# The first images of a two-block attention kernel, in another order of work on every engine

## The chip, the cores and the metric

The kernel runs on the 8 cores of one Trainium2 chip, four images of the batch of 32 on each; nothing passes between cores. The time is the device time of one execution in microseconds, which is that of the slowest core.

## What is computed

Two attention blocks run one after the other on images of 128 channels and 32 x 32 = 1024 pixels (tokens). Both have this form, with 32 groups in the first block and 8 in the second, and with weights of their own:

```python
xn  = group_norm(x) * gamma + beta
q, k, v = Wq @ xn + bq, Wk @ xn + bk, Wv @ xn + bv
sim = q.T @ k * C ** -0.5
out = softmax(sim) @ v
x   = x + Wo @ out + bo
```

## The kernel before

The weights are folded first (`setup`, L626): G from Wq and Wk, so that scores are (G·hn)·hn, and `ext_t` from Wv and Wo with two more columns for the bias terms. A value that needs full precision is kept as a high and a low part in fp32r, and a product is three matmuls, high·high, high·low and low·high (`split_product`, L643). `hn` is the normalised image; `g` is G·hn, made in pieces called qa (tokens 0 to 127), q0 (128 to 511) and q1 (512 to 1023) for the first image, and q0 and q1 for the others; v0, v1, v2 are the values of token tiles 0 to 2, 3 to 5 and 6 to 7 (`project`, L661).

Each of the 8 images of a core (4 in each block) is a step of 8 slots, one per tile of 128 queries. In a slot PE makes a tile's scores (`scores`, six matmuls of 512 columns, L736, L737, L739), DVE takes the maximum (L985), ACT the exponential (L559), POOL or ACT divides by the sum (L428, L566), PE transposes the probabilities (L766, eight products), ACT and DVE split them (L550, L1002), and PE multiplies by the values (`products`, L645 to L647). Transposes and products of an image lie six slots behind its scores. Every engine has one in-order list, written out by hand, and waits on semaphores; nothing is moved by a scheduler.

Ahead of this lies the opening. SP (L371 to L378) loads image 0 in two halves, the vectors, the weights of block 0, image 1, the weights of block 1, and images 2 and 3. The weights of a block are one DMA of 128 x 4 x 128 values, in pieces of 512 bytes, since each matrix lies in SBUF behind two columns of padding; POOL puts bk there (L416). Block 0's statistics go DVE (`statistics`) → PE (`average` "mean", L659) → DVE → PE (`average` "var") → DVE `var_eps` (L898) → POOL `rstd` (L422) → DVE `gain` (L907) and `shift` (L909). On DVE the low part of G and its biases (`setup_g`, L849 to L854), which wait for the folded weights, stand between `var_eps` and `gain`. Then DVE, ACT and POOL normalise image 0, and PE makes qa, q0, the first half of the first scores, v0, and so on. Between these PE does products of the identity with itself (`warm`, L623), whose results nobody reads: 9, then 2, 0, 2 and 0, by the table `WARM`.

The step functions then run the opening's scores of image 0 (`opening`, L791), and from step 1 on a common loop (L824) over slots.

## Time and profile before

| | |
|---|---|
| median of 3 runs | 288.34 us (287.81 to 289.21) |
| the profiled execution's own time | 288.75 us |
| its span on the slowest core (core 2) | 287.0 us |
| spans of the other cores | 284.5 to 286.6 us |
| PE busy | 278.0 us, 97% |
| DVE busy | 222.5 us, 78% |
| ACT busy | 209.7 us, 73% |
| POOL busy | 72.3 us, 25% |

The page follows the slowest core. A span is the time from a core's first to its last instruction; the execution's own time is 1.75 us longer than the longest span. Timelines give times from the start of a core's span. PEclk is the share of TensorE's full clock that was granted; its levels are 0.5 (1.2 GHz) and 1.0 (2.4 GHz). Each fp32 matmul counts as two passes, so the row of one identity product shows x2.

### The profile page before, as it was taken

To read this page: it belongs to the slowest core of one execution; us is meant where nothing else is said; L and a number is where in the kernel's file an instruction comes from. 1 tells how busy PE (TensorE), PEld (TensorE's weight loads), DVE (VectorE), ACT (ScalarE), POOL (GpSimd) and SP (SyncE) were. 2 spreads that over 40 slices of the span, in tenths; PEclk is the share of its full clock that TensorE was granted. 3 is DMA by queue.
4 is the path that set the end of the run, shared out by engine and by line. 5 is a ranking of instruction groups with operands and counts; after the bars stand their busy time and mean duration, and the time that the engine had idled before them with its cause. 6 is when DMAs were issued, how large, how long until landed. Compare 5 with 4: busy or idle time off the path is not lost.

```text
span 287.0 us, 4357 instructions; the slowest of 8 cores (284.5 to 287.0 us)
## 1 busy us (share of the span) xinstructions
PE 278.0 (97%) x1537; PEld 234.5 (82%) x1537; DVE 222.5 (78%) x489; ACT 209.7 (73%) x350; POOL 72.3 (25%) x84
## 2 busy tenths in 40 slices
PE   6899899999999999999999999999999999999995
PEld 6787678888888888888888888888888888888883
DVE  2579869969797878977798788978888796877663
ACT  1336687788678887698867887699867887777841
POOL 4508910450026200451006400351004500111000
PEclk9579999999999999999999999999999999999999
DMA  4800000000000000000000000000100010000100
GB/s 122 244 0 3 0 0 2 1 0 2 0 2 2 0 0 0 2 0 3 1 0 2 0 0 0 2 0 2 74 1 2 0 73 0 2 0 0 76 37 37
DMA packets 2661, 5.00 MB, mean 17 GB/s; under 512 B 336, under 2 KB 1360, under 8 KB 2640
## 3 DMA queue, kind: packets, MB, share of 16 engines
q1 hardware_dynamic: 2640, 4.73, 5.0%
q8 instruction: 12, 0.20, 0.3%
q14 instruction: 9, 0.07, 0.1%
HBM read 2.63 MB, written 2.10 MB: 16 GB/s over the span
## 4 chain that ended last, share of the span: by engine, by line
PE 88%; DVE 4%; ACT 4%; DMA 2%; issue 1%; SPq 0%; DVEq 0%
PE ps_trans L766 17%; PE ps_out L645 11%; PE ps_out L647 10%; PE ps_out L646 10%; PE ps_scores L736 9%; PE ps_scores L737 9%; PE ps_scores L739 9%; PE ps_front L680 4%; DMA w_raw<-in_weights 2%; ACT probs L559 2%; DVE ps_scores L985 1%; PE ps_front L645 1%; PE ps_scores L766 1%; PE ps_front L647 1%; PE ps_front L646 1%
## 5 line engine op out<-in xcount | busy, mean ns | idle before, releaser
L550 ACT ACTIVATE probs_t_high<-ps_trans 128x512 fp32r<-128x512 f32 x120 | 65.1, 596 | 28.5 <-PE ps_trans L766 26.4
L985 DVE CUSTOM_DVE_ANT_0 ps_scores<-ps_scores,row_term 128x1024 f32<-128x1024 f32 x62 | 76.1, 1228 | 9.0 <-PE ps_scores L739 7.4
L1002 DVE TENSOR_TENSOR probs_t_low<-ps_trans,probs_t_high 128x512 fp32r<-128x512 f32 x120 | 77.1, 684 | 7.0 <-ACT probs_t_high L550 6.0
L559 ACT ACTIVATE probs<-ps_scores,neg_max 128x1024 f32<-128x1024 f32 x62 | 69.5, 1121 | 6.9 <-DVE neg_max L985 6.9
L766 PE MATMUL ps_trans<-identity,probs 128*128 128x128 f32 x480 | 62.3, 273 | 0.9 <-ACT probs L559 0.9
L766 PEld LDWEIGHTS ps_trans<-identity,probs 128*128 128x128 f32 x480 | 55.6, 140 | 8.2 <-POOL probs L428 1.3
L645 PE MATMUL ps_out<-probs_t_high,v_high 128*128 128x512 f32 x128 | 55.9, 437 | 0.0
L736 PE MATMUL ps_scores<-hn_s_high,g_high 128*128 128x512 f32 x122 | 50.1, 411 | 0.6 <-ACT probs L559 0.6
L647 PE MATMUL ps_out<-probs_t_high,v_low 128*128 128x512 f32 x128 | 50.4, 394 | 0.0
L646 PE MATMUL ps_out<-probs_t_low,v_high 128*128 128x512 f32 x128 | 50.2, 392 | 0.0
L737 PE MATMUL ps_scores<-hn_s_low,g_high 128*128 128x512 f32 x122 | 48.1, 395 | 0.0
L428 POOL TENSOR_SCALAR probs<-probs,inv_sum 128x1024 f32<-128x1024 f32 x28 | 31.5, 1127 | 54.7 <-DVE inv_sum L993 54.5
L566 ACT ACTIVATE probs<-probs,inv_sum 128x1024 f32<-128x1024 f32 x36 | 41.3, 1146 | 0.5 <-DVE inv_sum L993 0.5
L739 PE MATMUL ps_scores<-hn_s_high,g_low 128*128 128x512 f32 x122 | 37.8, 391 | 0.0
L422 POOL TENSOR_TENSOR rstd<-var_eps,minus_half 128x1 f32<-128x1 f32 x8 | 4.4, 555 | 113.5 <-DVE var_eps L898 113.5
L647 PEld LDWEIGHTS ps_out<-probs_t_high,v_low 128*128 128x128 f32 x128 | 24.0, 188 | 5.7
L736 PEld LDWEIGHTS ps_scores<-hn_s_high,g_high 128*128 128x128 f32 x122 | 23.3, 191 | 5.2 <-ACT probs L559 1.0
L645 PEld LDWEIGHTS ps_out<-probs_t_high,v_high 128*128 128x128 f32 x128 | 24.2, 189 | 3.7 <-DVE probs_t_low L1002 0.5
L739 PEld LDWEIGHTS ps_scores<-hn_s_high,g_low 128*128 128x128 f32 x122 | 22.9, 188 | 5.2
L737 PEld LDWEIGHTS ps_scores<-hn_s_low,g_high 128*128 128x128 f32 x122 | 23.1, 190 | 4.4
L646 PEld LDWEIGHTS ps_out<-probs_t_low,v_high 128*128 128x128 f32 x128 | 24.3, 190 | 2.9
L454 POOL TENSOR_TENSOR hn_s_low<-hn,hn_s_high 128x512 fp32r<-128x512 f32 x15 | 19.5, 1297 | 14.8 <-ACT hn_s_high L514 14.7
(126 smaller groups left out, 285.9 us busy)
## 6 DMA issues: line engine op xcount, KB each, us to landing
image<-in_x SPq DMA_DIRECT2D x3, 512.0 KB, 9.3
out<-result SPq DMA_DIRECT2D x3, 512.0 KB, 3.1
image<-in_x SPq DMA_DIRECT2D x2, 256.0 KB, 3.3
w_raw<-in_weights SPq DMA_DIRECT2D x2, 256.0 KB, 7.2
out<-result SPq DMA_DIRECT2D x2, 256.0 KB, 2.0
column<-in_vectors SPq DMA_DIRECT2D x1, 6.0 KB, 3.5
```

The source lines that it names most:

```text
L550: act.activation(probs_t[slot % 2][HIGH][:, part], trans_banks(slot, now)[:, part], ACT.Copy) \
L559: act.activation(probs[parity][:, tile, :], scores_banks(a, tile)[:, :], ACT.Exp, scale=-1.0, bias=neg_max[parity][:, tile:tile + 1], accu ...
L566: act.activation(probs[parity][:, tile, :], probs[parity][:, tile, :], ACT.Copy, scale=inv_sum[parity][:, tile:tile + 1]).then_inc(act_div ...
L645: pe.matmul(ps, stationary[HIGH], moving[HIGH], start=start, stop=False)
L646: pe.matmul(ps, stationary[HIGH], moving[LOW], start=False, stop=False)
L647: return pe.matmul(ps, stationary[LOW], moving[HIGH], start=False, stop=stop)
L736: pe.matmul(ps, queries[HIGH], hn_split[parity][HIGH][:, keys], start=True, stop=False)
L737: pe.matmul(ps, queries[HIGH], hn_split[parity][LOW][:, keys], start=False, stop=False)
L739: mm = pe.matmul(ps, queries[LOW], hn_split[parity][HIGH][:, keys], start=False, stop=True)
L766: mm = pe.transpose(trans_banks(slot, now)[:, at:at + P], probs[parity][:, 4 * half + j, key:key + P], identity[:, :])
L985: dve.tensor_tensor_reduce(out=banks[:, :], in0=banks[:, :], in1=row_term[parity][:, tile:tile + 1].broadcast_to([P, N]), scale=-1.0, scal ...
L1002: dve.tensor_tensor(low_part[:, part], trans_banks(slot, now)[:, part], high_part[:, part].bitcast(F32), ALU.subtract).then_inc(trans_empt ...
```

## The change

**Loads.** The padding is gone, so a row of a block's weights is contiguous. They come in two DMAs, each of 128 x 256 values: the query and key matrices first (ahead of the vectors), then the other two (behind them). Block 1's likewise. SP issues two DMAs more ahead of images 2 and 3.

**Folding.** `setup` on PE is split in `fold_scores` and `fold_values`; bk is no longer placed by POOL, and a sixth product (128x2) makes its terms. ACT makes `ext_t` in place of DVE. `WARM` is 9, 3, 1 and 6.

On PE, from the first average of image 0 on, before (L623 are the identity products, L659 the averages, L634 to L640 the folds, L645 to L647 with g_t qa and q0):

```order
L659 MATMUL ps_front<-mean_var,averager 128x1
L623 MATMUL ps_scores<-identity 128x128 x2
L659 MATMUL ps_out<-spread,averager 128x1
L634 MATMUL ps_scores<-w_raw 128x130
L635 MATMUL ps_scores<-column,w_raw 128x1
L637 MATMUL ps_scores<-w_raw 128x128
L638 MATMUL ps_scores<-column 128x1
L640 MATMUL ps_scores<-column,w_raw 128x1
L623 MATMUL ps_scores<-identity 128x128 x2
L645 MATMUL ps_front<-hn_s_high,g_t_high 128x128
L646 MATMUL ps_front<-hn_s_low,g_t_high 128x128
```

And now, in the same place (L644, L685, L653 to L666, L671 to L673; L716 is v0):

```order
L685 MATMUL ps_front<-mean_var,averager 128x1
L644 MATMUL ps_scores<-identity 128x128 x3
L685 MATMUL ps_out<-spread,averager 128x1
L644 MATMUL ps_scores<-identity 128x128
L653 MATMUL ps_scores<-w_raw 128x128
L655 MATMUL ps_scores<-column,w_raw 128x1
L656 MATMUL ps_scores<-column,w_raw 128x2
L663 MATMUL ps_scores<-w_raw 128x128
L664 MATMUL ps_scores<-column 128x1
L666 MATMUL ps_scores<-column,w_raw 128x1
L644 MATMUL ps_scores<-identity 128x128 x6
L671 MATMUL ps_front<-hn_s_high,g_t_high 128x128
```

There are three identity products between the averages in place of two, one behind them in place of none, and six ahead of qa in place of two; v0 goes ahead of q0. Behind this piece q1 of image 0 goes between the two halves of the first scores, where v0 was, and the scores of tile 1 come behind both halves.

On DVE, from `var_eps` of image 0 on, before:

```order
L898 TENSOR_SCALAR var_eps<-ps_out 128x1
L849 SCALAR_TENSOR_TENSOR g_t_low<-ps_scores,g_t_high 128x128
L852 TENSOR_SCALAR g_bias<-ps_scores 128x1
L854 COPY ext_t<-ps_scores 128x2
L907 TENSOR_TENSOR gain<-rstd,column 128x1
L909 SCALAR_TENSOR_TENSOR shift<-neg_mean,gain,column 128x1
L915 TENSOR_SCALAR hn<-image,gain,shift 128x128
L915 TENSOR_SCALAR hn<-image,gain,shift 128x384
L922 TENSOR_TENSOR hn_s_low<-hn,hn_s_high 128x128
```

And now:

```order
L953 TENSOR_SCALAR var_eps<-ps_out 128x1
L962 TENSOR_TENSOR gain<-rstd,column 128x1
L964 SCALAR_TENSOR_TENSOR shift<-neg_mean,gain,column 128x1
L908 TENSOR_SCALAR g_bias<-ps_scores 128x1
L910 COPY ext_t<-ps_scores 128x2
L970 TENSOR_SCALAR hn<-image,gain,shift 128x128
L901 SCALAR_TENSOR_TENSOR g_t_low<-ps_scores,g_t_high 128x128
L977 TENSOR_TENSOR hn_s_low<-hn,hn_s_high 128x128
L970 TENSOR_SCALAR hn<-image,gain,shift 128x384
```

`gain` and `shift` stand ahead of everything that needs the weights, and the first 128 columns of hn have their low part made before the other 384 are begun.

On POOL, from the end of image 0's normalising on, before (from the first division of probabilities):

```order
L428 TENSOR_SCALAR probs<-probs,inv_sum 128x1024
L422 TENSOR_TENSOR rstd<-var_eps,minus_half 128x1
L428 TENSOR_SCALAR probs<-probs,inv_sum 128x1024
L436 TENSOR_SCALAR hn<-image,gain,shift 128x512
L442 TENSOR_SCALAR hn_s_high<-image,gain,shift 128x512
L428 TENSOR_SCALAR probs<-probs,inv_sum 128x1024
L454 TENSOR_TENSOR hn_s_low<-hn,hn_s_high 128x512
```

And now (from image 1's `rstd`):

```order
L426 TENSOR_TENSOR rstd<-var_eps,minus_half 128x1
L440 TENSOR_SCALAR hn<-image,gain,shift 128x512
L446 TENSOR_SCALAR hn_s_high<-image,gain,shift 128x512 x2
L432 TENSOR_SCALAR probs<-probs,inv_sum 128x1024
L458 TENSOR_TENSOR hn_s_low<-hn,hn_s_high 128x512
L432 TENSOR_SCALAR probs<-probs,inv_sum 128x1024 x3
```

Image 1's `rstd` and three of its four normalising operations stand ahead of the first division.

**Order up to step 1's third slot.** The opening of each engine is one list that runs through slots 0, 1 and 2 of step 1, and the loop starts at slot 3. On PE, v0 and q0 of image 1 go around the scores of tile 6 of image 0; the scores of tile 7 go ahead of the first transposes; v1 and v2 of image 1 go before the first products; the scores of image 1's tile 0 go ahead of image 0's second transposes, and those of its tile 1 ahead of image 0's first products. From slot 3 on the order is the old one. The core of the diff:

```diff
-FIRST_FRONT = ("mean", "var", "qa", "q0", "v0")
-IN_OPENING = ((1, "mean"), (0, "q1"), (1, "var"), (0, "v1"), (0, "v2"), (1, "q0"), (1, "v0"))
-BEHIND_SCORES = {(1, 0): (1, "q1"), (1, 1): (1, "v1")}
+IN_OPENING = ((0, "qa"), (0, "v0"), (0, "q0"), (0, "q1"), (1, "mean"), (1, "var"), (0, "v1"), (0, "v2"), (1,
+              "v0"), (1, "q0"), (1, "v1"), (1, "v2"), (2, "mean"), (1, "q1"))
+BEHIND_SCORES = {}
 SECOND_SETUP = (1, 4)
-WARM = (9, 2, 0, 2, 0)
+WARM = (9, 3, 1, 6)
 BEHIND_TRANSPOSES = {}
-AT_END = {(1, 1): (1, "v2")}
+AT_END = {}
...
             sp.dma_start(image[0][:, HALF:N], images[0][:, HALF:N]).then_inc(first_image_second_half_loaded, 16)
+            sp.dma_start(w_raw[0][:, 0:2, :], weights[0][:, 0:2, :]).then_inc(score_weights_loaded[0], 16)
             sp.dma_start(column[:, :], vectors).then_inc(vectors_loaded, 16)
-            sp.dma_start(w_raw[0][:, :, PAD:PAD + C], weights[0]).then_inc(weights_loaded[0], 16)
+            sp.dma_start(w_raw[0][:, 2:4, :], weights[0][:, 2:4, :]).then_inc(value_weights_loaded[0], 16)
             sp.dma_start(image[1][:, :], images[1]).then_inc(image_loaded[1], 16)
-            sp.dma_start(w_raw[1][:, :, PAD:PAD + C], weights[1]).then_inc(weights_loaded[1], 16)
+            sp.dma_start(w_raw[1][:, 0:2, :], weights[1][:, 0:2, :]).then_inc(score_weights_loaded[1], 16)
+            sp.dma_start(w_raw[1][:, 2:4, :], weights[1][:, 2:4, :]).then_inc(value_weights_loaded[1], 16)
             for m in range(2, IMAGES):
                 sp.dma_start(image[m][:, :], images[m]).then_inc(image_loaded[m], 16)
...
                                    hn_split[f % 2][HIGH][:, part].bitcast(F32), ALU.subtract) \
                     .then_inc(hn_low_ready, 1)
-            def front(f, parity, work):
-                reciprocal_spread(f)
-                normalised(f, work.source, 1)
-                high_hn(f, work.source, 1)
-                low_hn(f, 1)
-            def opening(after):
+            def opening(zero, one, two):
+                reciprocal_spread(0)
+                normalised(0, zero.source, 1)
+                high_hn(0, zero.source, 1)
+                low_hn(0, 1)
+                reciprocal_spread(1)
+                normalised(1, one.source, 0)
+                high_hn(1, one.source, 0)
+                high_hn(1, one.source, 1)
                 divide(0, 0, 0)
-                reciprocal_spread(1)
+                low_hn(1, 0)
                 divide(1, 0, 1)
-                normalised(1, after.source, 0)
-                high_hn(1, after.source, 0)
                 divide(2, 0, 2)
-                low_hn(1, 0)
                 divide(3, 0, 3)
-                normalised(1, after.source, 1)
-                high_hn(1, after.source, 1)
+                normalised(1, one.source, 1)
                 low_hn(1, 1)
                 divide(4, 0, 4)
                 divide(5, 0, 5)
...
             def setup(l):
                 act.wait_ge(setup_pe, setup_score_ready(l))
-                act.activation(g_t[l][HIGH][:, :], setup_banks(l)[0][:, PAD:PAD + C], ACT.Copy, scale=SCALE) \
+                act.activation(g_t[l][HIGH][:, :], setup_banks(l)[0][:, 0:C], ACT.Copy, scale=SCALE) \
                     .then_inc(setup_act, 1)
+            def setup_ext(l):
+                act.wait_ge(setup_pe, SETUP_PE * (l + 1))
+                act.activation(ext_t[l][:, 0:C], setup_banks(l)[1][:, 0:C], ACT.Copy).then_inc(setup_act, 1)
...
                 for _ in range(times):
                     pe.matmul(ps_scores[0][:, 0:P], identity[:, :], identity[:, :], start=True, stop=True)
-            def setup(l):
-                pe.wait_ge(weights_loaded[l], 16)
-                pe.wait_ge(bk_placed, l + 1)
+            def fold_scores(l):
+                pe.wait_ge(score_weights_loaded[l], 16)
                 if l == 1:
                     pe.wait_ge(front_emptied, use(2, "var") + 1)
-                scores_, rest = setup_banks(l)
-                pe.matmul(scores_[:, 0:PAD + C], matrix(l, "q"), bk_and_k(l), start=True, stop=True)
-                pe.matmul(scores_[:, PAD + C:PAD + C + 1], matrix(l, "k"), vector(l, "bq"),
+                scores_, _ = setup_banks(l)
+                pe.matmul(scores_[:, 0:C], matrix(l, "q"), matrix(l, "k"), start=True, stop=True)
+                pe.wait_ge(vectors_loaded, 16)
+                pe.matmul(scores_[:, EXT:EXT + 1], matrix(l, "k"), vector(l, "bq"), start=True, stop=True)
+                pe.matmul(scores_[:, C:EXT], matrix(l, "q"), vector(l, "bk").broadcast_to([P, EXT - C]),
                           start=True, stop=True).then_inc(setup_pe, 1)
+            def fold_values(l):
+                pe.wait_ge(value_weights_loaded[l], 16)
+                _, rest = setup_banks(l)
                 pe.matmul(rest[:, 0:C], matrix(l, "v"), matrix(l, "o_t"), start=True, stop=True)
                 pe.matmul(rest[:, C:C + 1], vector(l, "bq").broadcast_to([P, P]), vector(l, "bk"),
...
                 block = f // IMAGES
-                if f == 0 and name in ("qa", "v0"):
-                    pe.wait_ge(setup_dve, SETUP_G if name == "qa" else SETUP_DVE)
+                if name == "qa":
+                    pe.wait_ge(setup_dve, 3)
+                if (f, name) == (0, "v0"):
+                    pe.wait_ge(setup_act, SETUP_ACT)
+                    pe.wait_ge(setup_dve, 2)
                 if f == 2 and name == "q0":
                     pe.wait_ge(setup_dve, 2 * SETUP_DVE)
-                if f == 0 and name in ("qa", "q0", "v0"):
+                if f < 2 and name in PIECES:
+                    if (f, name) == (0, "v0"):
+                        pe.wait_ge(first_hn_ready, 2)
+                    else:
+                        pe.wait_ge(hn_ready, HN_READY[f, name])
+                elif f == 0 and name in ("qa", "q0"):
                     pe.wait_ge(first_hn_low_ready, 1 if name == "qa" else 2)
                 else:
...
+                warm(WARM[1])
+                average("var", 0)
+                warm(WARM[2])
+                fold_scores(0)
+                fold_values(0)
+                warm(WARM[3])
+                project("qa", 0)
+                project("v0", 0)
+                project("q0", 0)
+                scores_of_half(0, 0, 0, 0)
+                project("q1", 0)
+                scores_of_half(0, 0, 0, 1).then_inc(scores_ready, 1)
                 average("mean", 1)
-                project("q1", 0)
-                score(2)
+                scores(1, 0, 0, 1)
                 average("var", 1)
-                score(3)
+                scores(2, 0, 0, 2)
                 project("v1", 0)
-                score(4)
                 project("v2", 0)
-                score(5)
-                score(6)
+                scores(3, 0, 0, 3)
+                scores(4, 0, 0, 4)
+                scores(5, 0, 0, 5)
+                project("v0", 1)
+                scores(6, 0, 0, 6)
                 project("q0", 1)
-                transposes(0, 0, 6, after)
-                score(7)
-                project("v0", 1)
-                transposes(0, 0, 7, after)
+                scores(7, 0, 0, 7)
+                transposes_half(0, 0, 6, one, 0)
+                transposes_half(0, 0, 6, one, 1)
+                project("v1", 1)
+                scores(8, 1, 1, 0)
+                transposes_half(0, 0, 7, one, 0)
+                transposes_half(0, 0, 7, one, 1)
+                project("v2", 1)
+                scores(9, 1, 1, 1)
                 products(0, 0, 7)
+                average("mean", 2)
+                scores(10, 1, 1, 2)
+                transposes_half(1, 1, 0, two, 0)
+                transposes_half(1, 1, 0, two, 1)
+                products(1, 1, 0)
+                project("q1", 1)
+                transposes_half(1, 1, 1, two, 0)
+                transposes_half(1, 1, 1, two, 1)
+                products(1, 1, 1)
+                transposes_half(1, 1, 2, two, 0)
+                transposes_half(1, 1, 2, two, 1)
+                products(1, 1, 2)
...
+            pipeline(opening, step)
         @block_ctx.vector
         def _(dve):
-            def setup_g(l):
+            def setup_low(l):
                 bank_ = setup_banks(l)[0]
+                dve.wait_ge(setup_act, SETUP_ACT * l + (1 if l == 0 else SETUP_ACT))
+                dve.scalar_tensor_tensor(g_t[l][LOW][:, :], bank_[:, 0:C], SCALE, g_t[l][HIGH][:, :].bitcast(F32),
+                                         ALU.mult, ALU.subtract).then_inc(setup_dve, 1)
+            def setup_biases(l):
+                bank_ = setup_banks(l)[0]
+                dve.wait_ge(setup_act, SETUP_ACT * l + (1 if l == 0 else SETUP_ACT))
+                dve.tensor_scalar(g_bias[l][:, :], bank_[:, EXT:EXT + 1], SCALE, None, ALU.mult) \
+                    .then_inc(setup_dve, 1)
+                dve.tensor_copy(ext_t[l][:, C:EXT], bank_[:, C:EXT]).then_inc(setup_dve, 1)
+            def setup_rest(l):
+                bank_ = setup_banks(l)[1]
                 dve.wait_ge(setup_act, SETUP_ACT * (l + 1))
-                dve.scalar_tensor_tensor(g_t[l][LOW][:, :], bank_[:, PAD:PAD + C], SCALE,
-                                         g_t[l][HIGH][:, :].bitcast(F32), ALU.mult, ALU.subtract) \
-                    .then_inc(setup_dve, 1)
-                dve.tensor_scalar(g_bias[l][:, :], bank_[:, PAD + C:PAD + C + 1], SCALE, None, ALU.mult) \
-                    .then_inc(setup_dve, 1)
-                dve.tensor_copy(ext_t[l][:, C:EXT], bank_[:, 0:PAD]).then_inc(setup_dve, 1)
-            def setup_rest(l):
-                bank_ = setup_banks(l)[1]
-                dve.wait_ge(setup_pe, SETUP_PE * (l + 1))
-                dve.tensor_copy(ext_t[l][:, 0:C], bank_[:, 0:C]).then_inc(setup_dve, 1)
                 dve.tensor_copy(r_bias[l][:, :], bank_[:, C:C + 1]).then_inc(setup_dve, 1)
                 dve.tensor_tensor(b_out[l][:, :], bank_[:, C + 1:C + 2], vector(l, "bo"), ALU.add) \
...
+            def opening(zero, one, two):
+                statistics(0, zero)
+                spreads(0)
+                variance(0)
+                gain_and_shift(0, 0)
+                setup_biases(0)
+                first_normalised(zero.source, FIRST_PARTS[0])
+                setup_low(0)
+                first_low_hn(0, FIRST_PARTS[0])
+                first_normalised(zero.source, FIRST_PARTS[1])
+                setup_rest(0)
+                first_low_hn(1, FIRST_PARTS[1])
+                low("qa", 0)
+                statistics_of_half(1, one, 0)
+                row_terms("v0", 0)
+                statistics_of_half(1, one, 1)
+                statistics_together(1)
                 low_values("v0", 0)
+                low("q0", 0)
+                low("q1", 0)
                 spreads(1)
-                maximum(1)
-                low("q1", 0)
-                reciprocal(0)
+                maxima(0, 0, 0, 0)
                 variance(1)
-                maximum(2)
-                reciprocal(1)
+                maxima(1, 0, 0, 1)
+                gain_and_shift(1, 0)
                 row_terms("v1", 0)
-                gain_and_shift(1, after.block)
-                maximum(3)
-                reciprocal(2)
+                maxima(2, 0, 0, 2)
+                row_terms("v2", 0)
+                reciprocals(0, 0, 0)
+                reciprocals(1, 0, 1)
                 low_values("v1", 0)
-                row_terms("v2", 0)
-                maximum(4)
-                reciprocal(3)
+                maxima(3, 0, 0, 3)
+                maxima(4, 0, 0, 4)
+                reciprocals(2, 0, 2)
+                maxima(5, 0, 0, 5)
+                reciprocals(3, 0, 3)
                 low_values("v2", 0)
-                maximum(5)
-                reciprocal(4)
-                maximum(6)
+                statistics_of_half(2, two, 0)
+                maxima(6, 0, 0, 6)
+                row_terms("v0", 1)
+                low_values("v0", 1)
                 low("q0", 1)
...
```

## Rows read from the trace of the kernel before

**Rows 1.** Cores: span and mean granted TensorE clock of each.

```profile
core 2: 287.0 us, clock 0.982
...
core 3: 284.5 us, clock 0.994
...
core 6: 286.6 us, clock 1.000
```

**Rows 2.** The page, part 1: busy us (share of the span) of each engine.

```profile
PE 278.0 (97%) x1537; PEld 234.5 (82%) x1537; DVE 222.5 (78%) x489; ACT 209.7 (73%) x350; POOL 72.3 (25%) x84
```

**Rows 3.** Timeline of core 2: start us, us, engine, line, what, [idle before <-releaser].

```profile
6.76 0.38 PE L659 MATMUL ps_out<-spread,averager 128*128 128x1 f32 x2
...
7.50 0.56 POOL L422 TENSOR_TENSOR rstd<-var_eps,minus_half 128x1 f32<-128x1 f32 x1 [1.80 <-DVE var_eps L898]
...
8.33 0.80 PE L634 MATMUL ps_scores<-w_raw 128*128 128x130 f32 x2 [1.18 <-DMA w_raw<-in_weights]
...
10.04 0.15 DVE L907 TENSOR_TENSOR gain<-rstd,column 128x1 f32<-128x1 f32 x1
...
10.22 0.22 DVE L909 SCALAR_TENSOR_TENSOR shift<-neg_mean,gain,column 128x1 f32<-128x1 f32 x1
...
10.56 0.83 POOL L436 TENSOR_SCALAR hn<-image,gain,shift 128x512 f32<-128x512 f32 x1 [2.49 <-DVE shift L909]
...
11.89 0.44 PE L645 MATMUL ps_front<-hn_s_high,g_t_high 128*128 128x128 f32 x1 [0.20 <-issue]
...
12.82 1.29 POOL L454 TENSOR_TENSOR hn_s_low<-hn,hn_s_high 128x512 fp32r<-128x512 f32 x1
...
24.43 0.84 DVE L907 TENSOR_TENSOR gain<-rstd,column 128x1 f32<-128x1 f32 x1
...
50.77 0.40 PE L736 MATMUL ps_scores<-hn_s_high,g_high 128*128 128x512 f32 x1
```

**Rows 4.** Windows of core 2: stretch, length, busy (x) by engine, PEclk, DMA share, GB/s.

```profile
8.30:11.80 3.50, 3.36 (x14) 3.07 (x14) 2.03 (x9) 1.37 (x3) 1.24 (x2) 0.51 0.92 254
11.80:18.60 6.80, 6.71 (x21) 5.64 (x22) 4.04 (x11) 1.44 (x3) 2.23 (x2) 0.50 0.19 78
18.60:27.30 8.70, 8.70 (x46) 7.18 (x44) 7.82 (x23) 5.23 (x9) 4.43 (x6) 1.00 0.01 3
27.30:31.50 4.20, 2.74 (x11) 1.62 (x11) 3.96 (x10) 3.55 (x8) 4.20 (x5) 1.00 0.00 0
31.50:50.70 19.20, 18.64 (x109) 15.67 (x110) 15.29 (x34) 14.52 (x26) 5.27 (x5) 1.00 0.00 1
```

**Rows 5.** Waits of PE on core 2, 11.8 to 50.8: total us, times, longest.

```profile
PE ps_trans L766 <- ACT probs L559: 0.9, 1, 0.9
PE ps_scores L736 <- ACT probs L559: 0.6, 1, 0.6
```

**Rows 6.** Timeline of core 3, PE.

```profile
7.41 0.49 PE L634 MATMUL ps_scores<-w_raw 128*128 128x130 f32 x2 [0.65 <-DMA w_raw<-in_weights]
...
8.54 0.69 PE L623 MATMUL ps_scores<-identity 128*128 128x128 f32 x4
...
48.27 0.40 PE L736 MATMUL ps_scores<-hn_s_high,g_high 128*128 128x512 f32 x1
```

**Rows 7.** Timeline of core 6, PE.

```profile
8.56 0.80 PE L634 MATMUL ps_scores<-w_raw 128*128 128x130 f32 x2 [0.20 <-DMA w_raw<-in_weights]
...
10.72 1.20 PE L623 MATMUL ps_scores<-identity 128*128 128x128 f32 x4
...
50.25 0.39 PE L736 MATMUL ps_scores<-hn_s_high,g_high 128*128 128x512 f32 x1
```

**Rows 8.** Windows of core 2, columns as in rows 4: the DMA share and GB/s.

```profile
3.00:4.00 1.00, 1.00 (x7) 1.00 (x7) 0.00 (x0) 0.00 (x0) 0.57 (x2) 1.00 0.94 338
...
4.00:5.00 1.00, 1.00 (x7) 1.00 (x7) 0.94 (x2) 0.00 (x0) 0.00 (x0) 1.00 0.27 24
...
6.50:7.50 1.00, 0.65 (x5) 0.42 (x4) 0.37 (x3) 0.00 (x0) 0.00 (x0) 1.00 1.03 294
```

293 lines of the change are left out of this document (148 added, 145 removed).

## The prediction

> **What bounds the kernel now.** I began with the table of cores: all eight spans lie within 2.5 us, core 2 is the slowest, and its granted clock is the lowest [rows 1]. The page's first part says that PE is busy for 97% of the span [rows 2], so outside the opening only PE work could be saved, and the change leaves that work alone. The question is how much of the opening is lost on PE. For that I took one instruction as an anchor: the first product of the scores of tile 3 of image 1 (slot 3 of step 1), from which on both kernels have the same list on every engine but for block 1's folding. It starts at 50.77 on core 2, 48.27 on core 3 and 50.25 on core 6 [rows 3, 6, 7]. Span less anchor is 236.2, 236.2 and 236.4 us. So what differs between cores is made before the anchor and carried to the end unchanged, and so will be what the change saves there.
>
> On core 2 the time to the anchor has two parts. The first product that makes g (qa) starts at 11.89 [rows 3]; from there to the anchor are 38.9 us. In the stretch from 11.8 to 18.6 PE is busy for 6.71 of 6.80 us with a PEclk of 0.50, the 1.2 GHz level; from 18.6 on it is 1.00 [rows 4]. PE stands still for 1.46 us between 27.3 and 31.5 and for 0.56 between 31.5 and 50.7 [rows 4], mostly for two exponentials [rows 5].
>
> **The first product, a gain of 1.8 us.** Two chains lead to qa. The statistics: `rstd` ends at 8.06, but `gain` starts at 10.04 and `shift` ends at 10.44 [rows 3], as DVE's list has three operations on the folded weights ahead of it, and PE begins to fold at 8.33, after 1.18 us of waiting for w_raw. With `gain` directly behind `var_eps`, `shift` ends 0.4 us after 8.1, at 8.5. From there to qa it is 1.45 us now, with 384 columns of hn in it that go behind: about 1.1, so 9.6.
>
> PE's own list is the later chain. Core 3 gives the folds at full clock: 8.54 - 7.41 = 1.13 us for five products [rows 6], 1.36 with a sixth; core 6 shows the same at half clock, 10.72 - 8.56 = 2.16 [rows 7]. Four identity passes take 0.69 and 1.20 us there. Half of the clock doubles the passes and not the drain of the last, so a pass is at most 0.13 and the drain 0.18; I take 0.12. The average of the variance starts at 6.76 [rows 3]; the third identity product ahead of it was partly waiting anyway: 0.1. Then 0.25 for the average, 0.24 for one identity product, 1.36 for the folds, 1.44 for six identity products: 10.15. Taking 10.1, the gain is 1.8; the bounds are 9.6 (the DVE chain) and 10.5 (0.13 a pass and nothing hidden).
>
> This needs the query and key matrices by 7.2. No row has a DMA of 256 values a row, so bounds: the images, in 2,048-byte pieces, move at 338 GB/s from 3 to 4 us, then the queues are nearly idle at 24 GB/s from 4 to 5, and the 512-byte pieces and image 1 run at 294 GB/s between 6.5 and 7.5 [rows 8]. Third in the queue and 128 KB, they would land at 4.6 if they follow the images at once, and at 8.3 if nothing changes. I take 5.3, since the row of 3 to 4 is nearest: one queue, long pieces. The Trainium skill, DMA: Bandwidth & Descriptors, Specifications, puts the least size for full rate at 512 bytes. By that the longer pieces gain nothing and only the earlier place and the halved size do; started as late as now (5.5) at the rate of rows 8, 128 KB take 0.45 us, so 6.0: the sum would stay, and rival (c) would get 8% in place of 5%.
>
> **From qa to the anchor, a gain of 4.6 us.** The products are the same ones. At full clock the 6.71 us lose half, 3.35. Without the 2.0 us of standing still and 0.1 in the first stretch, 38.9 - 3.35 - 2.1 = 33.4 us is pure work. What waits are left? POOL makes image 0's second low half from 10.56 (L436, start) to 14.11 (L454, end), 3.55 us behind `shift` [rows 3]; now it ends at 12.1 to 12.2, when PE, through qa, v0, q0 and half a tile of scores, wants it for q1: 0 to 0.2. The wait of 0.6 for tile 4's exponential goes with the `gain` that took 0.84 us at 24.43 in place of 0.15 at 10.04 [rows 3], while POOL divided: it now runs before POOL has a division. The wait of 0.9 before the first transposes [rows 5] is covered by tile 7's scores, which stand ahead of them. What is late next is DVE and ACT in image 1's first slots, and I leave 0.7 for that: 0.9 in all, between 0 and the present 2.1. So 34.3 us, and the anchor at 44.4 in place of 50.77.
>
> **Work added elsewhere.** The sixth product of block 1's fold costs PE 0.14 (a one-column product's share at full clock, less than 1.13/5). Two more DMA issues delay images 2 and 3 by about 1 us (an estimate, from the issues of one DMA each), and no row up to the anchor waits for them: nothing; if image 2's statistics, which now begin on DVE ahead of the anchor, came a microsecond late, it would be that microsecond. ACT takes a 128-column copy from DVE once a block, beside PE work: nothing; uncovered it would be 0.3. POOL loses two copies of 2 columns ahead of `rstd`, which waits for `var_eps` and not for them: nothing.
>
> **The sum.** 1.8 + 4.6 - 0.14 = 6.25 us on a core like core 2 with the clock held. But the time is that of the slowest of eight, and core 6 shows that a core can get the full clock late: its products still take 1.20 and 2.16 us at 10 us. Such a core loses half of every microsecond from about 7 until its clock comes, up to 3.4 us if that is at 13.8. I add 1.1 for the slowest of eight, a third of that. 6.25 - 1.1 = 5.15 us; 288.34 - 5.15 = **283.2 us**. The profiled execution was 0.4 us above the median with 1.75 us around its span, so its like would be 283.6 with a span of 281.9.
>
> **Rivals.** (a) **A core without its clock.** On one core of eight PE stays at half speed to 13.8 on nearly every execution, and the six identity products are then pure delay. For it: core 6; its record shows 1.000 [rows 1], but its rows are those of half clock [rows 7]. Against: PE has fewer pauses now between 5 and 12 us, where core 2 waited 1.18 for weights just ahead of the stretch at 0.51 [rows 3, 4]. The Trainium skill, TensorE: Matmul & The Clock Gate, Part 1, says that the slow start is a span of time and not a number of products, and that clock records on trn2 have been seen to be unreliable. Core 6's rows agree with the second; by the first the added products bring no clock forward there. Time: 288.34 - 6.25 + 3.4 = 285.5. Chance 18%.
>
> (b) **DVE's list paces PE.** DVE is busy for 7.82 of 8.70 us and 3.96 of 4.20 around 27 us [rows 4], and its work from 11.8 to 50.7 is 4.04 + 7.82 + 3.96 + 15.29 = 31.1 us, against 34.3 for PE now. It does not bound, but 91% leaves little room, and waits of 3.0 in place of 0.9 give 285.3. Chance 10%.
>
> (c) **The weights land no earlier,** so the change does not do what it says. Folds at 8.33 as now, clock lost as now: folds 2.6 and identity products 2.5 at half speed put qa at 13.4, and half clock to 18.6 costs 2.6 more: anchor 50.3, time 288.0. Against it: the idle queues from 4 to 5 us [rows 8]. Chance 5%.
>
> (d) **Slower.** The row of small products (identity, one-column) ahead of qa does not hold the clock, and it comes back later than at 18.6 on the slowest core. Each microsecond at half clock from 7.2 on costs 0.5. The gain of 6.25 is gone at 19.7, and the time is over 289.8 from 22.5 on; at 25 it is 291.0. Against: core 2 came back at 18.6 after long products from 11.9 on, and these now start earlier. Chance 3%.
>
> **How the numbers follow.** The forecast, with spans of waits and clock inside 281.1 to 284.6, has 64%. The low end is all waits gone and no late core: 288.34 - 6.25 - 0.9 = 281.2, and 0.1 for rounding. The high end takes in (a) and (b) with 0.4 us beyond them: 285.9. The rest of (a) and (b), (c) and (d) lie above. The three runs before lie 1.4 us apart, 0.5%, about what can be told from no change. Faster by more than that is all below 286.9: 64 + 18 + 10 = 92%. Within 0.5% is (c), 5%; slower is (d), 3%.
>
> **What would show it.** The anchor at 43.5 to 46 on every core and span less anchor at 236.4; w_raw no longer named ahead of the folds; qa near 10; PEclk 1.00 from about 5 us in most cores; no PE wait over 0.3 before the first transposes. Wrong would be: PEclk 0.50 in any stretch from 10 to 18 on several cores, a wait for w_raw, waits on DVE of over 2 us between qa and the anchor, or span less anchor above 237, which would mean that something is given back later.

## The result, and the profile after

The changed kernel takes 286.0 us, median of six executions (284.72 to 292.4), against 288.35 us for the kernel before (six, 286.98 to 289.21). Three of the six (286.5, 287.02 and 292.4 us) ran with a lower clock on one die or both and are left out of the ratios, here and below. The other three are 284.72, 285.02 and 285.51, and their ratio to the kernel before is 0.989, 95% interval 0.9866 to 0.9914. The forecast was 283.2 us, range 281.1 to 285.9: the middle one of the three, 285.02, lies in the upper part of the range, and the median of all six, 286.0, lies 0.1 us above its end.

The profiled execution took 285.02 us. First its cores, then the page's part 1.

```profile
core 0: 281.3 us, clock 1.000
...
core 3: 280.6 us, clock 0.998
core 4: 281.0 us, clock 0.991
...
core 6: 283.2 us, clock 0.987
```

```profile
PE 277.1 (98%) x1553; PEld 236.1 (83%) x1553; DVE 221.2 (78%) x487; ACT 210.1 (74%) x352; POOL 71.6 (25%) x82
```

Against [rows 1, 2]: cores 0 to 3 stand at 280.0 to 281.3, what the forecast's sum gives for a core that keeps its clock (287.0 - 6.25 = 280.75). Cores 4 to 7 have a lower mean clock, and the slowest are 6 and 7 at 283.2. So the sum holds on one die, and something takes up to 2.5 us on the other.

The opening on core 3, timeline of PE (start us, us, engine, line, what, [idle before <-releaser]), to be read against [rows 3, 6]:

```profile
7.42 0.47 PE L644 MATMUL ps_scores<-identity 128*128 128x128 f32 x2
...
7.72 0.39 PE L653 MATMUL ps_scores<-w_raw 128*128 128x128 f32 x2
...
10.32 0.30 PE L671 MATMUL ps_front<-hn_s_high,g_t_high 128*128 128x128 f32 x1
...
43.48 0.40 PE L755 MATMUL ps_scores<-hn_s_high,g_high 128*128 128x512 f32 x1
```

The folds start behind the identity product with no wait for w_raw, in 0.39 us a pair, the full clock. qa is at 10.32, the anchor (the first product of slot 3 of step 1) at 43.48 (before on this core 48.27). From the anchor to the last product it is 233.25 us, before 232.98. What PE still waits for up to the anchor on core 3:

```profile
PE ps_front L685 <- DVE mean_var L930: 0.2, 1, 0.2
PE ps_out L685 <- DVE g_low L1017: 0.2, 1, 0.2
```

The first of them comes ahead of qa, the second behind it. The waits of 0.9 and 0.6 us for exponentials [rows 5] are gone. The query and key matrices have landed by 5.1 to 6.7 us on the eight cores, where the one DMA of before had landed by 7.4 to 8.5. The other die, windows of core 6 and then of core 3 (stretch, length, busy (x) of PE, PEld, DVE, ACT, POOL, PEclk, DMA share, GB/s):

```profile
11.80:18.60 6.80, 6.58 (x34) 5.37 (x33) 6.39 (x17) 2.86 (x5) 1.65 (x2) 1.00 0.06 25
18.60:27.30 8.70, 8.70 (x43) 7.46 (x42) 8.06 (x21) 7.26 (x14) 8.27 (x9) 0.87 0.01 3
27.30:31.50 4.20, 4.20 (x25) 3.74 (x24) 4.20 (x11) 3.67 (x7) 1.71 (x2) 0.81 0.00 0
31.50:44.50 13.00, 13.00 (x71) 11.16 (x70) 9.77 (x26) 9.18 (x17) 3.35 (x3) 0.88 0.00 1
```

```profile
18.60:27.30 8.70, 8.70 (x46) 7.20 (x45) 8.58 (x22) 7.94 (x15) 8.64 (x9) 1.00 0.00 1
```

The stretch at 0.50 between 8 and 18 us [rows 4] is gone on all eight cores. On core 6 a third level stands in its records, neither 0.50 nor 1.00: 0.8125, from 21.2 us for 19.0 us; on cores 4 and 5 from 20 us for 13.8. PE is busy without a gap and gets through fewer products (43 against 46 in the window from 18.6 to 27.3). Two products of the scores, core 4 (0.81) and core 3 (1.00):

```profile
23.68 0.43 PE L756 MATMUL ps_scores<-hn_s_low,g_high 128*128 128x512 f32 x1
23.95 0.43 PE L755 MATMUL ps_scores<-hn_s_high,g_high 128*128 128x512 f32 x1
```

```profile
21.90 0.39 PE L756 MATMUL ps_trans<-hn_s_low,g_high 128*128 128x512 f32 x1
22.13 0.39 PE L755 MATMUL ps_trans<-hn_s_high,g_high 128*128 128x512 f32 x1
```

From start to start it is 0.27 us in place of 0.23 (0.26 in most such rows). From qa to the anchor cores 1 to 3 take 33.2 us, cores 4 and 5 34.9, cores 6 and 7 35.6: 1.7 and 2.4 us for 13.8 and 19.0 us of it, or 0.125 us a microsecond. Core 0 takes 34.1 for another reason: a wait of 1.0 us for `b_out`.

### The profile page after: what moved, and what is told of

Same layout as the page of the kernel before. It is cut to its first block, busy times and chain, and to the rows that moved or that the text cites. A ratio compares the mean times of both kernels' runs of the same rounds, so it can differ in the third digit from the quotient of the medians.

```text
span 283.2 us, 4390 instructions; the slowest of 8 cores (280.0 to 283.2 us)
## 1 busy us (share of the span) xinstructions
PE 277.1 (98%) x1553; PEld 236.1 (83%) x1553; DVE 221.2 (78%) x487; ACT 210.1 (74%) x352; POOL 71.6 (25%) x82
## 4 chain that ended last, share of the span: by engine, by line
PE 95%; DVE 2%; POOL 0%; issue 0%; POOLq 0%; DVEq 0%
PE ps_trans L785 19%; PE ps_out L671 11%; PE ps_out L673 11%; PE ps_out L672 10%; PE ps_scores L755 10%; PE ps_scores L756 10%; PE ps_scores L758 10%; PE ps_front L716 5%; PE ps_scores L644 2%; PE ps_scores L785 1%; PE ps_front L672 1%; PE ps_front L673 1%; PE ps_front L671 1%; PE ps_front L685 1%; PE ps_out L716 1%
## 5 line engine op out<-in xcount | busy, mean ns | idle before, releaser
L1027 DVE CUSTOM_DVE_ANT_0 ps_scores<-ps_scores,row_term 128x1024 f32<-128x1024 f32 x62 | 76.1, 1228 | 10.5 <-PE ps_scores L758 9.5
L785 PEld LDWEIGHTS ps_trans<-identity,probs 128*128 128x128 f32 x480 | 56.2, 141 | 7.3 <-issue 0.2
L671 PE MATMUL ps_out<-probs_t_high,v_high 128*128 128x512 f32 x128 | 55.9, 437 | 0.0
L673 PE MATMUL ps_out<-probs_t_high,v_low 128*128 128x512 f32 x128 | 50.5, 394 | 0.0
L673 PEld LDWEIGHTS ps_out<-probs_t_high,v_low 128*128 128x128 f32 x128 | 24.1, 188 | 5.7
L671 PEld LDWEIGHTS ps_out<-probs_t_high,v_high 128*128 128x128 f32 x128 | 24.3, 190 | 3.7 <-DVE probs_t_low L1043 0.5
(133 smaller groups left out, 283.2 us busy)
```

Of the source, the lines that this page charges most:

```text
L671: pe.matmul(ps, stationary[HIGH], moving[HIGH], start=start, stop=False)
L673: return pe.matmul(ps, stationary[LOW], moving[HIGH], start=False, stop=stop)
L785: mm = pe.transpose(trans_banks(slot, now)[:, at:at + P], probs[parity][:, 4 * half + j, key:key + P], identity[:, :])
L1027: dve.tensor_tensor_reduce(out=banks[:, :], in0=banks[:, :], in1=row_term[parity][:, tile:tile + 1].broadcast_to([P, N]), scale=-1.0, scal ...
```

## The experiments

The jobs ran on four chips; each ratio is to the kernel before on the same chip. An execution is called late here if it took over 285.5 us. The expectations speak of two theories of the 0.8125 level: by the load theory the cores' own dense work sets it off, by the chance theory it belonged to the one execution that was profiled. A late clock is a third thing, rival (a): a core that stays at half speed until about 14 us.

**again: the change, nothing edited.**

> The changed kernel once more, nothing edited. Load theory: the granted clock of 0.8125 is set off by all cores of a die multiplying without pauses between 10 and 20 us, so it comes in nearly every execution, on one die or both, from 19 to 22 us, and the slowest core stands 1.5 to 3.5 us behind the fastest; time 284.5 to 286.5, ratio to the kernel before 0.988 to 0.993. Chance theory: it belonged to one execution; then most runs have all eight spans within 1.5 us of 280.5 and a time of 282.3 to 283.5. Late-clock theory (rival a of the prediction): the slowest core is one whose 0.50 lasts past 10 us.

Measured: 284.42 us, ratio 0.988 (0.9823 to 0.9937). All eight cores have the 0.8125 level: 6.7 to 7.5 us long on cores 0 to 3, 15.2 us on cores 4 to 7, starting between 21.1 and 24.5. From qa to the anchor it is 33.9 to 34.0 and 35.0 to 35.1 us against 33.2 with the full clock. The slowest core stood 0.9 to 2.3 us behind the fastest in three executions, less than the load theory said, since here both dies lose. The fourth took 286.89, with core 3 at 285.1 and no other above 282.4. By its span that is a late clock; the execution has no timeline, and the mean clock of core 3 is 0.994, as in its neighbours. So both theories of a loss have a part, and it didn't belong to one execution.

**weights_undone: one DMA of four matrices behind the vectors** (in pieces of 512 bytes; block 1's weights likewise).

```
-            sp.dma_start(w_raw[0][:, 0:2, :], weights[0][:, 0:2, :]).then_inc(score_weights_loaded[0], 16)
             sp.dma_start(column[:, :], vectors).then_inc(vectors_loaded, 16)
-            sp.dma_start(w_raw[0][:, 2:4, :], weights[0][:, 2:4, :]).then_inc(value_weights_loaded[0], 16)
+            sp.dma_start(w_raw[0][:, :, 2:2 + C], weights[0]).then_inc(score_weights_loaded[0], 16)
```

> The change with its weights undone: one DMA of all four matrices in pieces of 512 bytes, behind the vectors, as before. By the prediction's rival (c): folds at 8.3 with a wait of about 1 us for w_raw ahead of them, clock at 0.50 soon after and back at 15 to 18.6, anchor near 50, time 287 to 289. If the wait for the weights is not what takes the clock away: only 0.6 to 1.1 us lost, anchor at 44.1 to 45, time 285 to 287. Load theory: no 0.8125 on cores that only come to full clock after 15 us.

Measured: 286.49 us, ratio 0.9919 (0.9887 to 0.995); five executions of seven late. PE waits for w_raw on three cores of eight, by 1.4, 1.3 and 0.7 us:

```profile
PE ps_scores L650 <- DMA w_raw<-in_weights: 1.4, 1, 1.4
```

That is core 4; its clock held. Core 1 waited 1.3 and fell to 0.50 at 9.3 for 6.8 us. So the loss is about 2 us against the run again, and not rival (c)'s 5 (the two intervals overlap, so its size is not firm; the waits are): the wait comes on some cores, and only sometimes takes the clock. The load theory's line failed: core 1, back at full clock only at 16.1, had 0.8125 from 25.1 as its neighbour had, and core 3, a late one at half speed until 14.2, from 26.5.

**identity_undone: identity products as before.**

```
-WARM = (9, 3, 1, 6)
+WARM = (9, 2, 0, 2)
```

> The change with the identity products as before (9, 2, 0, 2 in place of 9, 3, 1, 6). If they hold the clock up: 0.50 for some microseconds between 8 and 18 on several cores, 1 to 3 us slower, 286.5 to 289. If the work itself holds it now that PE doesn't wait for weights: qa 0.2 us earlier (the low half of hn ends 0.2 before the last identity product), 0 to 0.3 us faster, and the 0.8125 stretch stays under both the load and the chance theory.

Measured: 286.8 us, median of nine executions (a tenth took 320.47), ratio 0.9931 (0.9897 to 0.9965). PE stands 0.6 to 1.0 us ahead of qa on seven cores. Cores 2 and 5, where a second stop of 1.0 us for `b_out` follows within 1 us, fell to 0.50 for 3.4 us at 11.6 and 11.7; the other five kept the clock. Seven executions of nine were late, against nine of 24 with the change and its two near copies below; chance could still make that difference. On core 0 qa comes 2.77 us behind the first fold, on core 3 of the change 2.60: without the products it isn't earlier, since DVE's list ends no sooner. They fill the stop and cost nothing, and without them two cores of eight lost their clock.

**zero: normalised images of zeros.**

```
-dve.tensor_tensor(gain[:, :], rstd[:, :], vector(block, "gamma"), ALU.mult)
+dve.tensor_tensor(gain[:, :], rstd[:, :], zero[:, :], ALU.mult)
```

> The change with gain multiplied from a column of zeros in place of gamma, so that the normalised images, and with them all scores, are zero (the output is then not the reference's); every instruction and its order as in the change. Load theory: operands that don't toggle draw less, so no record of 0.8125 on any core, all eight spans within 1.5 us, slowest 280.5 to 281.5, time 282.2 to 283.3. Chance theory: as in the run without the edit. A cost that is in the order of the work and not in the clock: time stays at 285.

The edit also adds a write of the zeros on POOL at the start, so PE begins at 1.92 us in place of 1.88.

Measured: 282.0 and 282.25 us in two executions, 285.65 and 286.76 in two in which one or two cores lost time to the clock. The cores of the last:

```profile
core 4: 280.4 us, clock 1.000
core 5: 284.9 us, clock 0.988
core 6: 279.0 us, clock 0.998
```

No core has a record of 0.8125, on the chip on which the change had it on all eight, and qa to anchor is 33.1 to 33.2 us on every core but 5. This holds beyond the profile: in the 20 executions with full operands on this chip (again, weights_undone and identity_undone) the mean clock of cores 4 to 7 is at most 0.990, in the four with zeros at least 0.998 but for core 5 in the profiled one. The order of the work on PE is the same, so the level depends on the operands: the load theory stands here, the chance theory falls. The late clock does not go with the operands: in the execution of 285.65 cores 3 and 5 stand at 283.6 and 283.8 with a mean clock of 1.000. The Trainium skill, TensorE: Matmul & The Clock Gate, Part 1, tells of a peak-current limiter that takes a whole die to 13/16 of the clock once three of its cores run dense matmuls, holds it there while the load lasts, and is not set off by zero operands. 13/16 is 0.8125, and the zeros agree. Two things do not agree: here it ends by 41 us, with 240 us of the same work to come, and on one die a pair of cores can have it for 13.8 us and the other for 19.0.

Core 5 waited 1.7 us for the second half of w_raw between two folds and then had 0.50 for 6.8 us:

```profile
PE ps_scores L665 <- DMA w_raw<-in_weights: 1.7, 1, 1.7
```

**before_again and before_third: the kernel before.**

> The kernel before, nothing edited, for its clock records beside those of the change on one chip. Load theory as first put (only the denser opening sets 0.8125 off): no 0.8125 record on any core. Broader load theory (all cores multiply random operands at full clock for about 10 us, whatever the order): records of 0.8125 on one die or both, starting later than in the change by about what its dense work starts later (24 to 30 us in place of 20 to 24), and costing part of what they cost in the change, since PE stands still there anyway. Time 288.3, within 0.3%.

> The kernel before, nothing edited, once more, as the profile of the first repeat was of a disturbed execution. Broader load theory: 0.8125 on at least one die, starting at 24 to 30 us; the mean clocks of 0.976 to 0.984 in its other executions were made of a stretch of 0.50 (0.006 to 0.018) and one of 0.8125 (about 0.010). Narrow load theory: only 0.50 and 1.00.

Measured: 288.36 us both times (ratios 1.0002 and 1.0000). The first's profile is of an execution of 555.66 us and is not used. The second has 0.8125 on cores 6 and 7, from 25.4 us for 15.1 us, so the narrow theory falls: the change did not bring the level in. What it cost before: core 6 against core 2, which had the same 3.4 us at 0.50. Windows of core 2, then of core 6:

```profile
25.60:40.70 15.10, 13.98 (x78) 11.25 (x77) 11.36 (x28) 11.52 (x20) 8.29 (x8) 1.00 0.00 0
```

```profile
25.60:40.70 15.10, 14.33 (x69) 12.17 (x70) 10.82 (x25) 10.87 (x20) 8.68 (x9) 0.81 0.00 0
```

At full clock PE stands still 1.12 us there, at 0.81 only 0.77; part of the slower work takes the place of waiting. From qa to the anchor core 6 takes 38.3 us, core 2 37.3: 1.0 for 15.1 us. Cores 7 and 1, with 6.8 us at 0.50 each, differ by 0.2. In the change, with no waiting left, the same 15 us cost 1.9.

The profile also has a clean core of before: core 0, at 1.00 all through, 282.8 us, and 36.2 us from qa to the anchor.

It shows one stop more that core 2 [rows 3] hides. Ahead of qa PE stands still on every core, 1.1 us on core 7 and 1.3 on the others. Seven of the eight fell to 0.50, at 9.8 to 13.6: core 7 ahead of this stop and 1.5 us behind its wait of 0.9 for w_raw, the others within it or behind it. The profile of before has the same stop on core 3, which fell at 11.8:

```profile
PE ps_front L645 <- issue: 1.3, 1, 1.3
```

On core 2, at half speed since 8.4, only 0.20 of it is left [rows 3], so the forecast, made on that core, saw the wait for the weights and not this one.

**before_both: two parts of the change in the order of before.**

```
+            sp.dma_start(w_raw[0][:, 0:2, PAD:PAD + C], weights[0][:, 0:2, :]).then_inc(weights_loaded[0], 16)
             sp.dma_start(column[:, :], vectors).then_inc(vectors_loaded, 16)
-            sp.dma_start(w_raw[0][:, :, PAD:PAD + C], weights[0]).then_inc(weights_loaded[0], 16)
+            sp.dma_start(w_raw[0][:, 2:4, PAD:PAD + C], weights[0][:, 2:4, :]).then_inc(value_weights_loaded, 16)
...
-                setup_g(0)
                 gain_and_shift(f, work.block)
+                setup_g(0)
```

> The kernel before with two parts of the change alone: the query and key matrices in a DMA of their own ahead of the vectors (still pieces of 512 bytes), and gain and shift ahead of the folded weights on DVE. The order of the slots is as before. If the opening's clock and first product are a separate gain: folds at 7.2 to 7.7 with no wait over 0.4 for w_raw, qa at 10.0 to 10.5, no 0.50 stretch on most cores; cores with the clock held save 3.4 + 1.5 us of core 2's 287, spans 281.5 to 283, the 2.0 us of waits at tiles 4 and 7 stay; the slowest core still has a late clock or 0.8125: time 285 to 287. If it needs the new order as well: no better than 287.5.

Measured: 288.13 us, ratio 0.9992 (0.998 to 1.0004). The second case of the expectation came, no better than 287.5. Waits of PE on core 2:

```profile
PE ps_front L648 <- issue: 1.8, 1, 1.8
PE ps_trans L769 <- ACT probs L561: 0.8, 1, 0.8
PE ps_scores L739 <- ACT probs L561: 0.6, 1, 0.6
```

Folds come at 7.1 in place of 8.3, but DVE makes both parts of hn (1.09 us) ahead of the first low part, and with two identity products PE has nothing to do for 1.8 us before qa. Six cores, with stops of 1.6 to 1.8 us there, fell to 0.50 at 10.7 to 12.1; core 7 came to full clock only at 17.8; only core 6 (283.1, a stop of 1.5) kept it. Earlier inputs alone moved the stop to another place. In the change the half-tile order and the six products fill it; the products are undone in identity_undone, the half-tile order in no run by itself.

**short_pieces: the change with weights in pieces of 512 bytes.**

```
-            sp.dma_start(w_raw[0][:, 0:2, :], weights[0][:, 0:2, :])
+            sp.dma_start(w_raw[0][:, 0:2, 2:2 + C], weights[0][:, 0:2, :])
```

(and so for the other three DMAs)

> The change with the weights in pieces of 512 bytes (the padded tile of before) but in the new DMAs and the new order. If the place in the queue brings the weights early: folds and qa as in the change, time as in the change within 0.3%. If the long pieces matter: the weights land 0.5 us or more later, more cores wait at the folds and lose the clock, 285.5 to 288. By the Trainium skill, DMA: Bandwidth & Descriptors, Specifications, 512 bytes is enough for full rate: no difference.

Measured: 284.42 us, ratio 0.991 (0.9873 to 0.9946), four executions late of ten. No core waits for w_raw, and the query and key matrices land at 5.3 to 6.9 us, 5.1 to 6.7 in the change. The place in the queue brings the weights early; an effect of the longer pieces isn't seen. That agrees with the Trainium skill, DMA: Bandwidth & Descriptors, Specifications, by which 512 bytes are enough for full rate. The profile has a late core: core 0, with qa at 14.07 and a span of 285.1, and a mean clock record of 0.993.

**both_fixes: two stops removed.** On core 0 of the change the first operation of POOL on hn started at 9.09 and DVE's at 9.18; there DVE's took 0.75 and 1.50 us in place of 0.34 and 0.47 on core 3, where DVE started at 9.05. The Trainium skill, SBUF — State Buffer, Who interferes with whom, says that where a DVE instruction in a two-port mode and one of GpSimd want the pair of ports they share, the first to issue has it for its whole length and the other waits. The first pair of rows agrees: DVE's operation ends 0.08 us behind POOL's. For the second it is less plain, since DVE's of 1.50 us starts 0.02 us ahead of POOL's in the records.

```
-                setup_biases(0)
                 first_normalised(zero.source, FIRST_PARTS[0])
+                setup_biases(0)
...
+                warm(3)
                 fold_values(0)
-                warm(WARM[3])
+                warm(3)
```

> The change with two repairs: DVE makes the first 128 columns of hn ahead of the biases, so that it stands at its port ahead of POOL's first operation (no wait of 1.0 for b_out on any core); and three of the six identity products stand ahead of the value fold, so that its matrices may land 0.35 us later without a stop of PE. Cores without a late clock: unchanged, 279.5 to 282.5. If the late clocks come from those stops: fewer executions with a core above 284, median 283.8 to 284.6. If they come by chance: one execution in four as with the change, median 284.4 or more.

Measured: 284.87 us, ratio 0.991 (0.9873 to 0.9947), four late of ten. No core waits for `b_out`; nor does one in again's profile, so that alone doesn't show the repair, and in the change the wait lay on a core that doesn't set the time. Core 6 had a new one of 0.7 for the low half of hn. Four late executions of ten are as many as without the edit (five of 14), so nothing here puts the late clocks down to these stops.

**transposes_first: one reordering undone on PE.**

```
-                scores(7, 0, 0, 7)
                 transposes_half(0, 0, 6, one, 0)
                 transposes_half(0, 0, 6, one, 1)
+                scores(7, 0, 0, 7)
```

> The change with the two halves of the first transposes ahead of the scores of tile 7 on PE, as before. If those scores are what covers tile 3's exponential: PE waits 0.6 to 1.0 us there, the anchor and the span of every core are 0.5 to 1.0 later, and the time is 0.5 to 1.0 above that of the change. If the slot was free anyway, because ACT is earlier now: no wait over 0.3, same time. The 0.8125 stretch would hide part of it, as PE is then slower than the chain through DVE and ACT.

Measured: 286.72 us, median of four executions (a fifth took 320.55), ratio 0.994 (0.9906 to 0.9975), three of the four late, so a median that hangs on those. The trace is firmer. Core 0, at full clock:

```profile
PE ps_trans L785 <- POOL probs L432: 0.7, 1, 0.7
PE ps_out L685 <- DVE g_low L1017: 0.2, 1, 0.2
```

From qa to the anchor it takes 34.4 us, the change 33.2: 1.2 for this one pair of steps, 0.7 of it the wait and the rest PE's busy time (33.5 against 33.0 us). On cores 4 to 7 with 15.1 us at 0.8125 it takes 35.4 to 35.7 against 35.0: 0.4 to 0.7, the rest hidden as expected.

**early_warm and early_warm_2: PE starts 0.8 us earlier.**

```
+                dve.memset(filled[:, :], 1.0).then_inc(filled_made, 1)
                 statistics(0, zero)
...
-                    pe.matmul(ps_scores[0][:, 0:P], identity[:, :], identity[:, :], start=True, stop=True)
+                    pe.matmul(ps_scores[0][:, 0:P], filled[:, :], filled[:, :], start=True, stop=True)
...
-WARM = (9, 3, 1, 6)
+WARM = (11, 3, 1, 6)
```

> The change with identity products on a tile of ones that DVE fills first, in place of the identity that POOL has ready at 1.88 us: PE starts at about 1.0 us, with 11 products in place of 9. If a late clock comes from where the start of PE's work falls, with too little of it in the first microseconds: full clock on all cores by 5 to 7 us, at most one execution in ten with a core above 284.2 us, median 283.8 to 284.4. If it comes by chance, whatever PE does: 3 to 5 executions of ten, as with the change, median 284.4 to 286.5. The 0.8125 stretch stays in both.

> The early products on the tile of ones once more, since six executions with one late core do not tell one in six from the 10 in 24 of the change and its two near copies. If the earlier start is what brings the clock: again at most one or two executions in ten above 285.5, median 283.9 to 284.4. If the first six were luck: three or more of ten above 285.5, median up to 286.

Measured: 284.07 us, ratio 0.9869 (0.9843 to 0.9895), one late of six; then, on another chip, 282.36 us, ratio 0.9799 (0.9777 to 0.982), none of five. PE starts at 1.11 in place of 1.88. The cores of the second:

```profile
core 0: 279.2 us, clock 0.998
...
core 3: 279.8 us, clock 1.000
...
core 5: 280.5 us, clock 1.000
core 6: 280.2 us, clock 0.997
```

No core has 0.8125 in the profile of this chip, and qa to anchor is 33.1 to 33.2 us on all eight; all five executions took 281.89 to 282.49. The first job, the same program, had 0.8125 on all cores (6.1 to 7.3 us on die 0, 15.1 on die 1) and stood at 283.96 to 284.23 but for one of 285.97. So 1.7 us between the two are the chip's and not the program's. Whether the start brings fewer late clocks, 1 of 11 against 9 of 24 for the change and its two near copies (the expectation counted one of 285.27 as well), leans that way and doesn't settle it.

## Why the prediction was right, and where it was off

**What bounds it.** Right. From the anchor on, PE's list takes 233.2 us on every core against 233.0; the sixth fold product and what goes with it cost 0.2 where 0.14 stood. The tail behind the last product is 3.2 to 3.9 us, where before it was 3.2 to 3.6 in one profile and 3.2 to 3.8 in the other. By it span less anchor reaches 237.0 and 237.1 on cores 2 and 3, the prediction's sign that something is given back later; before_third's tails are as long without the change, so it is not the change's.

**The first product (10.1).** It came between 9.6 and 10.84, median 10.5, against a median of 10.95 before. The 1.8 us were core 2's, the second latest of the eight. The chains were named rightly; the folds begin when the variance arrives, at 7.0 to 8.2, and that differs more between cores than core 2's row showed. The low part of hn was there at 10.07 on core 3, not at 9.6: identity products and DVE's list are about even. The weights landed in time on all cores in the profile (by 5.1 to 6.7 where 5.3 was taken); in another run one core had to wait 1.7 us for the second half.

**From qa to the anchor (34.3).** 33.2 on a clean core, 1.1 better. The pure work was right (33.4 against 33.0); the mis-sized term is the 0.9 us for new waits, of which 0.2 came. DVE is busy 8.58 of 8.70 us around 23 us and still doesn't pace PE: rival (b) didn't occur. Of core 2's 38.9 - 33.2 = 5.7 us, 38.9 - 36.2 = 2.7 are clock and 3.0 are the order, by the clean core of before; I had 3.35 and 1.2. Of the 3.0, 2.0 are standing still (2.22 us on the clean core, 0.23 on core 1 of the change) and 1.0 is busy time of the same products (33.99 against 32.92). The stretch at half clock was worth 2.7 us and not half of its 6.7, and part of the difference is waiting that it hid: core 2 stands still 2.01 us, the clean core 2.22.

**The slowest of eight (1.1).** The term that missed. It was sized by a core that gets its full clock late (rival (a), 18%). That exists: nine of 24 executions of the change and its two near copies were late and took 286.3 to 287.9, above rival (a)'s 285.5. In one of them, short_pieces' profile, the late core is seen; in the others it is read from spans. But in the rest, the forecast's case, the slowest core is set by a level that no row of before's profile had. It costs 1.9 to 2.4 us where I had 1.1 for a late core: span 283.2 in place of 281.9, and anchors of 46.3 and 46.4 on cores 6 and 7 where 43.5 to 46 were expected. Part of how near the sum came is luck. On core 7 qa is 0.7 us later than summed, the work up to the anchor without the level 1.1 shorter and the end 0.5 longer, and these cancel. The case that was given 64% also went no further than 284.6; the 285.02 lies in the stated range because that took in rivals (a) and (b), and neither of them made it. Without the level and without a late core, by operands or by chip, the time is 281.9 to 282.5 (the latter with PE started early), which is what 288.34 - 6.25 = 282.1 says for cores that keep their clock.

**Which part does it.** The new order's later half is worth 3.0 us on a clean core, 1.2 of it in the scores of tile 7 ahead of the transposes. The rest is the clock, and for that both stops of PE ahead of qa have to go, the one before the folds by the early weights, the one behind them by the half-tile order and the identity products: without the early weights 286.5 us, without the products 286.8, with weights and `gain` alone in the old order 288.1. The clock records bear it out more firmly than these medians. In seven profiles, of the change and of the runs that keep both parts and full operands (again, short_pieces, both_fixes, transposes_first and the two early_warm), no stop up to 12.5 us is over 0.95 us and no core of 56 has a record of 0.50 between 8 and 18 us. In before_third and before_both 15 cores stop for 1.1 to 1.8 us and 13 of them have one; the sixteenth is a late core. The kernel before barely feels which chip it is on (288.17 to 288.56); with most of its cores losing the clock at 8 to 14 us, one such core probably always sets its time.

Open is what makes a core's clock come late when PE has no pause, as on core 3 of identity_undone, whose folds took twice as long as at full clock although its windows give a PEclk of 1.00 there:

```profile
7.92 0.78 PE L653 MATMUL ps_scores<-w_raw 128*128 128x128 f32 x2
```

and why cores 4 to 7 have the longer stretch at 0.8125. That a less busy DVE or POOL would shorten it wasn't tried.

## What to carry over

A program on several cores lasts as long as its unluckiest core, and the slowest core of one profile is the one with the most ill luck in it. The 6.25 us summed on core 2 held 2.7 for a clock that other cores had lost for a shorter time: the mean span of the eight fell by 4.0 us (285.45 to 281.45), and from the clean core of before (282.8) to cores 0 to 3 of the change (280.0 to 281.3) it is 1.5 to 2.8. Sum a change on a core that has its full clock all through, and look for one in a second profile if the first has none, as its waits are the true ones. Inputs that come earlier gain nothing if the engine then stops for the next thing; fill the stop, or move it where slack is.

## What the hardware showed beyond what was expected

- A third clock level, 0.8125, between 19.9 and 40.8 us only. Its start and length are the same within 0.3 us on both cores of a pair (0 and 1, 2 and 3, and so on), and differ between pairs: 7.5 and 6.7 us in one profile, none and 3.7 in another. With no waits on PE it costs 0.125 us a microsecond, so the same work takes 14% longer there, where 0.8125 of the clock would by itself make it 23%.
- It is absent with zero operands, and was absent on one chip of those used with the full ones (there in all five executions of early_warm_2, by their mean clocks of 0.997 or more).
- A stop of 1.3 us took the clock from one core and one of 1.4 us didn't take it from another in the same execution.
- DVE's operation on 384 columns took 1.50 us in place of 0.47 on core 0, where it started within 0.02 us of one of POOL's. On the other cores of that profile DVE's first operation on hn had started 0.05 to 0.06 us ahead of POOL's, on core 0 it was 0.09 behind.
